# A hand-written drain for the attention stage of a gated attention and mixture-of-experts block, with a second bank for the last batch

## The chip, the core and the metric

The kernel runs on one core of a Trainium2 chip. The metric is the device time of one execution in microseconds (us), and shorter is better. Five engines work side by side and meet through semaphores: TensorE (PE in the rows, with its weight loads as PEld), VectorE (DVE), ScalarE (ACT), GpSimd (POOL), and SyncE (SP), which only issues transfers here.

## The reference

The block takes 16 batches of 128 tokens by 128 channels. It does cross-attention from a memory with 16 heads of 8 channels, adds the result through a gate, and then runs a routed feed-forward layer with 16 experts, of which each token uses 4.

```python
x = x + tanh(g_xattn) * xattn(ctx, layernorm(x), bias, seq_len)   # 16 heads of 8, softmax over 128 keys
h = layernorm(x)
xn = h * rsqrt(mean(h * h) + EPS) * norm_scale
logits = xn @ wg + bg                                  # 16 experts
vals, idx = top_k(logits, 4); gates = softmax(vals)    # spread back over the 16 experts
hid = xn @ w1[e] + b1[e]                               # 256 columns: a even, b odd
a = min(hid[::2], 7); b = clip(hid[1::2], -7, 7)
s = a * sigmoid(1.702 * a) * (b + 1)
x = x + tanh(g_ffn) * (h + sum_e gate[e] * (s @ w2[e] + b2[e]))
```

## The kernel before, in words

Each engine has its own instruction stream, written by hand. The order on an engine is the order of the code, and nothing reorders it. Two stages follow one another.

The **attention stage** handles one batch per step, as a pipeline over the engines. `run_batches` calls the same `step(b, ...)` on each engine for b = 0 to 18, and in a step the parts of several batches stand side by side: the logits of batch b+1, the exponentials of batch b, the weighted values and the output of batch b-1 (`weighted_values`, `evacuate_pv`, `attention_T`, and on VectorE `denominators`, `attention`, `add_attention` and the statistics), the second normalisation of batch b-2 (`norms` on GpSimd, `token_norm` on VectorE) and the transposition and routing of batch b-3 (`token_T`, `tokens`, `route`, `tokens_lo`). From step 14 on there is less and less to start. Steps 15 to 18 are the drain: the same step function runs with most of its parts left out. All weighted values and their transposed form use one PSUM bank, bank 6 (`p_pv`, `p_attT`, `p_att`), so `weighted_values(b)` waits for `x1_ready` of the batch before, that is for `add_attention(b-1)`.

The **gates** are worked out in two parts (`PARTS`): the first twelve batches in the drain, the last four behind it. `gate_logits`, `largest_gates`, `softmax_gates` run on VectorE; `exponentials` on ScalarE; `gates_T` transposes the gates on TensorE; `evacuate_gates` and `gate_rows_out` copy them out. The halves of the gates in 16 bits (`gst`, a cast and a subtraction) are made on VectorE.

The **expert stage** goes over four groups of four batches (512 columns) and, in each, over 16 experts. Per expert TensorE does `up` (two halves, three products each), for the first eight `spread_gate`, and `down` three experts later. ScalarE does the SiLU and a copy of the hidden values in 16 bits (`hidden_hi`), VectorE a clip (L918), the gated product (L923, L928) and the hidden value (L938), GpSimd the low half (L434). In group 0 the weights of each expert are also split into high and low halves: `expert_hi` on ScalarE, `expert_lo` on GpSimd (w1) and on VectorE (w2). `EARLY_EXPERTS` says how many experts are split ahead of group 0; the rest follow inside it, that many experts ahead.

Of the kernel before, what the change touches and what calls it, by code (L numbers as in the profile page):

```python
# [15 lines left out]
ALU = mybir.AluOpType  # L16
# [9 lines left out]
GROUP = 4  # L26
# [16 lines left out]
EARLY_EXPERTS = 4  # L43
# [7 lines left out]
def flamingo_block(nc, x, ctx_mem, seq_len, g_xattn, g_ffn, key_bias, norm_scale, wg, bg, w1, b1, w2, b2, out):  # L51
# [4 lines left out]
    with ExitStack() as stack:  # L56
# [9 lines left out]
        def ring(name, shape, dt=F32, slots=2):  # L66
# [100 lines left out]
        p_att = bank[6][:, 2 * S:4 * S].rearrange("p (h x) -> p h x", h=H)  # L167
        p_xnT = bank[7][:, 0:S]
# [15 lines left out]
        id_zero, id_ready, iota_ready, sel_step, gT_zero, dve_const, kx_ready, tanh_ready, tg_ready, kx_set = sems(  # L184
            "id_zero id_ready iota_ready sel_step gT_zero dve_const kx_ready tanh_ready tg_ready kx_set")
# [21 lines left out]
        gate_in = [sem(f"gate_in{slot}") for slot in range(GATE_SLOTS)]  # L207

# [40 lines left out]

        def max_row(i):  # L250

            return (i + 2) % NB
# [90 lines left out]
        def _(pool):  # L343
# [64 lines left out]
            def step(b, half, par, exists):  # L408
# [11 lines left out]
                if at_step(b, B + 1):  # L420
                    for e in range(EARLY_EXPERTS // 2):
                        expert_lo(e)
                if at_step(b, B + 2):
                    for e in range(EARLY_EXPERTS // 2, EARLY_EXPERTS):
                        expert_lo(e)

            run_batches(pool, step)

            def group(n, first):
                for e in range(E):  # L430
# [5 lines left out]
                    if first and e + EARLY_EXPERTS < E:  # L436
                        expert_lo(e + EARLY_EXPERTS)

# [4 lines left out]
        def _(act):  # L443
# [38 lines left out]
            def evacuate_pv(b):  # L482
# [4 lines left out]
                nc.scalar.activation(pvs[:, :, :], p_pv, ACT.Copy).then_inc(pvs_ready, 1)  # L487
# [54 lines left out]
            def step(b, half, par, exists):  # L542
# [15 lines left out]
                if at_step(b, B):  # L558
                    exponentials(0)
                if at_step(b, B + 1):  # L560
                    act.wait_ge(w1_in, 16)
                    act.wait_ge(w2_in, 16)
                    for e in range(EARLY_EXPERTS // 2):
                        expert_hi(e)
                if at_step(b, B + 2):
                    gate_rows_out(0)
                    for e in range(EARLY_EXPERTS // 2, EARLY_EXPERTS):
                        expert_hi(e)
# [4 lines left out]

            exponentials(1)

# [62 lines left out]
        def _(dve):  # L638
# [63 lines left out]
            def denominators(b, par):  # L702

                dve.wait_ge(attT_done, b + 1)
                nc.vector.reciprocal(rden[par][:, :], p_att[:, :, DH]).then_inc(rden_ready, 1)

            def attention(b, par):
                dve.wait_ge(rden_ready, b + 1)
# [497 lines left out]
```

## Time and profile before

| | |
|---|---|
| time, median of 3 runs (lowest to highest) | 277.88 us (277.26 to 281.78) |
| the profiled execution: its own time, and its span | 279.87 us, 277.9 us |
| busy share of the span: TensorE, VectorE, ScalarE, GpSimd | 85%, 83%, 74%, 50% |
| mean granted TensorE clock | 0.95 |
| chain that ended last: TensorE, VectorE, GpSimd, ScalarE | 42%, 39%, 6%, 3% |

The busy shares are means over the two stages and the drain between them, and these have different limits. The span is the part of the execution that the rows cover; about 2 us of its own time lie around it. The expert stage's first VectorE instruction starts at 138.55 us.

### The profile page before, as it was taken

What the parts mean: (1) busy time and instruction counts of PE and PEld (TensorE: products, weight loads), DVE (VectorE), ACT (ScalarE), POOL (GpSimd) and SP (SyncE); (2) the same over time, 40 slices, a digit from 0 to 9 for tenths busy, and PEclk for the clock granted to TensorE, in tenths of its full rate; (3) what the DMA queues carried; (4) which work ended last, traced back from release to release, by engine and by line L of the source; (5) the groups of instructions that cost most, each with busy time, mean ns of one, the idle gap of its engine ahead of it and who ended that gap; (6) DMA issues with size and microseconds to landing.
All of it is one profiled execution on the core that took longest, in us unless ns stands there. A gap on an engine that the chain in (4) does not pass through costs nothing.

```text
span 277.9 us, 5952 instructions
## 1 busy us (share of the span) xinstructions
PE 237.4 (85%) x2023; PEld 120.9 (44%) x2023; DVE 231.4 (83%) x604; ACT 206.3 (74%) x417; POOL 138.0 (50%) x202
## 2 busy tenths in 40 slices
PE   0579888888888888483979999999999999999982
PEld 0335545555555555352524433344444444444430
DVE  5864899989999998558799999979997898988981
ACT  3544788888888887443879885888888879878870
POOL 2951344444444443133457776645654655655561
PEclk9999999999999999555699999999999999999999
DMA  3557900000000000000039564453533464853201
GB/s 66 169 141 187 334 24 2 4 4 0 2 2 4 4 0 2 0 4 0 10 87 144 83 118 126 141 142 113 153 126 141 119 153 137 146 134 122 69 0 38
DMA packets 19021, 22.59 MB, mean 81 GB/s; under 512 B 2816, under 2 KB 11312, under 8 KB 18992
## 3 DMA queue, kind: packets, MB, share of 16 engines
q1 hardware_dynamic: 18416, 22.21, 31.3%
q8 instruction: 16, 0.26, 0.4%
q14 instruction: 13, 0.11, 0.1%
q10 hardware_dynamic: 576, 0.01, 0.1%
HBM read 21.03 MB, written 1.18 MB: 80 GB/s over the span
## 4 chain that ended last, share of the span: by engine, by line
PE 42%; DVE 39%; issue 8%; POOL 6%; ACT 3%; DMA 1%; POOLq 0%; DVEq 0%; ACTq 0%
PE bank L1110 10%; PE bank L1112 10%; PE bank L1111 10%; DVE bank L690 10%; DVE bank L918 4%; DVE q2T L738 2%; PE bank L985 2%; PE bank L1011 2%; POOL hidl L434 2%; PE bank L1051 2%; DVE x1s L717 2%; DVE gated L923 2%; DVE bank L709 2%; POOL sel L404 1%; DVE xn L675 1%
## 5 line engine op out<-in xcount | busy, mean ns | idle before, releaser
L434 POOL TENSOR_TENSOR hidl<-hid,hidh 128x512 f16<-128x512 f32 x64 | 73.4, 1159 | 54.5 <-ACT hidh L581 54.5
L1110 PE MATMUL bank<-xh,w1h 128*128 128x512 f16 x128 | 49.3, 385 | 1.8 <-DVE hid L938 1.8
L581 ACT ACTIVATE hidh<-hid 128x512 f16<-128x512 f32 x64 | 40.0, 626 | 13.9 <-DVE hid L938 13.5
L1111 PE MATMUL bank<-xh,w1l 128*128 128x512 f16 x128 | 49.0, 383 | 0.0
L1112 PE MATMUL bank<-xl,w1h 128*128 128x512 f16 x128 | 49.0, 383 | 0.0
L479 ACT ACTIVATE prob<-bank 128x512 f32<-128x512 f32 x64 | 38.0, 593 | 14.6 <-PE bank L996 14.3
L690 DVE TENSOR_REDUCE bank<-bank 128x4 f32<-128x512 f32 x64 | 43.7, 689 | 3.9 <-PE bank L975 3.9
L614 ACT ACTIVATE bank<-bank,b1a 128x512 f32<-128x512 f32 x56 | 36.6, 654 | 8.2 <-PE bank L1112 7.9
L928 DVE SCALAR_TENSOR_TENSOR gated<-bank,call 128x512 f32<-128x512 f32 x56 | 38.1, 681 | 1.4 <-ACT bank L614 1.4
L918 DVE TENSOR_SCALAR bank<-bank,b1b 128x512 f32<-128x512 f32 x46 | 34.5, 749 | 0.0
L938 DVE SCALAR_TENSOR_TENSOR hid<-bank,gated 128x512 f32<-128x512 f32 x46 | 31.8, 691 | 1.6
L359 POOL TENSOR_TENSOR rs<-v,neg_half 128x2 f32<-128x2 f32 x16 | 11.2, 700 | 39.9 <-DVE v L733 39.9
L1051 PE MATMUL bank<-idh 128*128 128x512 f16 x98 | 28.4, 410 | 0.0
L996 PE MATMUL bank<-q2T,kqT 29*128 29x128 f16 x256 | 22.7, 233 | 5.7 <-DVE q2T L738 5.7
L1110 PE MATMUL bank<-hidh,w2h 128*128 128x512 f16 x64 | 24.4, 381 | 3.0 <-POOL hidl L434 2.9
L1011 PE MATMUL bank<-prob,vst 128*32 128x128 f32 x512 | 23.2, 306 | 2.7 <-issue 1.0
L1111 PE MATMUL bank<-hidh,w2l 128*128 128x512 f16 x64 | 24.3, 379 | 0.0
L1112 PE MATMUL bank<-hidl,w2h 128*128 128x512 f16 x64 | 24.3, 379 | 0.0
L354 POOL TENSOR_TENSOR rs<-rs,neg_half 128x1 f32<-128x1 f32 x16 | 8.8, 551 | 30.2 <-DVE rs L660 30.1
L975 PE MATMUL bank<-kqT 27*128 27x128 f16 x256 | 21.1, 232 | 2.5 <-DVE bank L690 1.4
L1110 PEld LDWEIGHTS bank<-xh,w1h 128*128 128x128 f16 x128 | 12.8, 100 | 20.4 <-DVE hid L938 3.4
L474 ACT ACTIVATE kqT<-bank 128x1024 f16<-128x1024 f16 x16 | 16.4, 1024 | 7.0 <-PE bank L964 7.0
(137 smaller groups left out, 433.4 us busy)
## 6 DMA issues: line engine op xcount, KB each, us to landing
call<-gates_dram SPq DMA_DIRECT2D x56, 256.0 KB, 3.4
call<-in_ctx_dram SPq DMA_DIRECT2D x16, 128.0 KB, 2.2
w1f<-in_L_ffn_w_dram SPq DMA_DIRECT2D x1, 2048.0 KB, 9.9
xall<-in_x_dram SPq DMA_DIRECT2D x16, 64.0 KB, 2.2
out_dram<-outb SPq DMA_DIRECT2D x4, 256.0 KB, 3.7
gates_dram<-gate_rows SPq DMA_DIRECT2D x16, 8.0 KB, 1.4
b2r<-in_L_ffn_b_dram SPq DMA_DIRECT2D x2, 8.0 KB, 3.0
len_i<-in_itok_Bx_dram ACTq DMA_DIRECT2D x1, 8.0 KB, 3.1
```

The lines of the kernel that those rows point to most:

```text
L434: nc.gpsimd.tensor_tensor(hidl[e % HID_SLOTS][:, :], hid[k % RING][:, :], hidh[e % HID_SLOTS][:, :], ALU.subtract).then_inc(hidl_ready, 1)
L479: nc.scalar.activation(prob[par][:, i, :, :].rearrange("p j s -> p (j s)"), p_exp[i % 2][:, :], ACT.Exp).then_inc(prob_ready, 1)
L581: nc.scalar.activation(hidh[e % HID_SLOTS][:, :], hid[k % RING][:, :], ACT.Copy).then_inc(hidh_ready, 1)
L614: nc.scalar.activation(target[:, :], p_ha(k)[:, :], ACT.Silu, bias=b1a[:, e:e + 1], scale=ALPHA / W_SCALE).then_inc(silu_ready, 1)
L690: nc.vector.tensor_reduce(p_mx[:, max_row(i):H:NB], p_max[i % 2][:, :].rearrange("p (j s) -> p j s", s=S), AX_X, ALU.max).then_inc(max_rea ...
L918: nc.vector.tensor_scalar(p_hb(k)[:, :], p_hb(k)[:, :], b1b[:, e:e + 1], W_SCALE * (1.0 - LIMIT), ALU.add, ALU.max).then_inc(lin_ready, 1)
L928: nc.vector.scalar_tensor_tensor(gated[par][:, :], p_ha(k)[:, :], SILU_CAP, gates, ALU.min, ALU.mult).then_inc(gated_ready, 1)
L938: nc.vector.scalar_tensor_tensor(hid[k % RING][:, :], p_hb(k)[:, :], W_SCALE * (1.0 + LIMIT), gated[par][:, :], ALU.min, ALU.mult).then_in ...
L1051: nc.tensor.matmul(p_spare, idh[:, :], idh[:, :].unsqueeze(1).to_broadcast([S, NB, S]), start=True, stop=True)
L1110: nc.tensor.matmul(dst, wh, ah, start=start, stop=False)
L1111: nc.tensor.matmul(dst, wl, ah, start=False, stop=False)
L1112: return nc.tensor.matmul(dst, wh, al, start=False, stop=stop)
```

## The change

`run_batches` ends after step 14 on every engine. What steps 15 to 18 did is written out by hand per engine. The last batch's values get a bank of their own: `pv_bank(b)` gives bank 4 for batch 15, and its `weighted_values` no longer wait for `x1_ready` of batch 14. The work on the gates is cut into smaller functions and placed between the batches' steps; the second part's marks and sums go into group 0 behind its experts 0 and 2. The cast and the subtraction that make `gst` move from VectorE to GpSimd (`split_gates`). `up(0, 0)` moves ahead of the last two routings and of `gates_T`. `EARLY_EXPERTS` falls from 4 to 3, so inside group 0 thirteen experts are split and not twelve. The wait for the last `res` moves from ahead of group 0 to `finish(0)`.

```diff
-EARLY_EXPERTS = 4
+EARLY_EXPERTS = 3
...
+        def pv_bank(b):
+
+            return (l_pv, l_attT, l_att) if b == B - 1 else (p_pv, p_attT, p_att)
...
-            for b in range(B + 3):
+            for b in range(B - 1):
                 peeled(b)
```

On GpSimd:

```diff
+            def split_gates(part):
+
+                r = PARTS[part]
+                pool.wait_ge(gate_ready, part + 1)
+                nc.gpsimd.tensor_copy(gst[:, r, 0:E], gate[:, r, :]).then_inc(ghi_ready, 1)
+                pool.wait_ge(ghi_ready, part + 1)
+                nc.gpsimd.tensor_tensor(gst[:, r, E:2 * E], gate[:, r, :], gst[:, r, 0:E], ALU.subtract).then_inc(gst_ready, 1)
...
+            tokens_lo(B - 3, 1)
+            expert_lo(0)
+            rescaling(B - 2, 0)
+            norms(B - 1, 1)
+            rescaling(B - 1, 1)
+            tokens_lo(B - 2, 0)
+            split_gates(0)
+            expert_lo(1)
+            tokens_lo(B - 1, 1)
+            expert_lo(2)
...
+                    if first and e == LAST_GATES - 2:
+                        split_gates(1)
```

On ScalarE:

```diff
+            exponentials(0)
+            tokens(B - 3, 1)
+            residual(B - 3, 1)
+            evacuate_pv(B - 1)
+            expert_hi(0)
+            tokens(B - 2, 0)
+            expert_hi(1)
+            residual(B - 2, 0)
+            tokens(B - 1, 1)
+            expert_hi(2)
             exponentials(1)
+            residual(B - 1, 1)
+            gate_rows_out(0)
```

On VectorE:

```diff
+            largest_gates(0)
+            token_norm(B - 3, 1)
+            shifted_gates(0)
+            marked_gates(0)
+            batch_out(B - 2, 0)
+            token_norm(B - 2, 0)
+            batch_out(B - 1, 1)
+            summed_gates(0)
+            token_norm(B - 1, 1)
+            softmax_gates(0)
+            expert_lo(0)
+            evacuate_gates(0)
             gate_logits(1)
             largest_gates(1)
...
+            shifted_gates(1)
+            expert_lo(1)
+            evacuate_gates(1)
+            expert_lo(2)
...
                     if first and e + EARLY_EXPERTS < E:
                         expert_lo(e + EARLY_EXPERTS)
+                    if first and e == 0:
+                        marked_gates(1)
+                    if first and e == 2:
+                        summed_gates(1)
+                        softmax_gates(1)
...
-            dve.wait_ge(res_ready, B)
```

On TensorE:

```diff
-                    if not early(b, 1):
+                    if 0 < b < B - 1:
                         pe.wait_ge(x1_ready, b)
...
+            token_T(B - 2, 0)
+            pe.wait_ge(xl_ready, GROUP)
+            up(0, 0)
+            route(B - 2, 0)
+            token_T(B - 1, 1)
+            pe.wait_ge(gst_ready, 1)
+            gates_T(0)
+            route(B - 1, 1)
+            gates_T(1)
```

`batch_out(b)` is the six VectorE steps from `denominators` to `token_variances`. `summed_gates` holds the selection and the sum of the softmax, `softmax_gates` the reciprocal and the product.

TensorE in the drain, from `token_T(12)` to the transposed values of batch 15, before. L1031 is `token_T`, L1011 the weighted values, L996 the shifted logits, L1020 `attention_T` and L1035 `route`; the number behind a name is its buffer:

```order
L1031 MATMUL bank7<-idf,xn0 128x128
L1011 MATMUL bank6<-prob0,vst0 32x128 x8
L996 MATMUL bank2<-q2T1,kqT1 128x128 x4
L1011 MATMUL bank6<-prob0,vst0 32x128 x8
L996 MATMUL bank3<-q2T1,kqT1 128x128 x4
L1020 MATMUL bank6<-idf,pvs 128x4x32 x2
L1035 MATMUL bank7<-wgs,xnT0 128x16
L1031 MATMUL bank7<-idf,xn1 128x128
L1011 MATMUL bank6<-prob1,vst1 32x128 x16
L1020 MATMUL bank6<-idf,pvs 128x4x32 x2
```

The same stretch in the changed kernel, where these lines are L1097, L1077, L1062, L1086 and L1101:

```order
L1077 MATMUL bank6<-prob0,vst0 32x128 x8
L1062 MATMUL bank2<-q2T1,kqT1 128x128 x4
L1097 MATMUL bank7<-idf,xn0 128x128
L1077 MATMUL bank6<-prob0,vst0 32x128 x8
L1062 MATMUL bank3<-q2T1,kqT1 128x128 x4
L1086 MATMUL bank6<-idf,pvs 128x4x32 x2
L1101 MATMUL bank7<-wgs,xnT0 128x16
L1077 MATMUL bank4<-prob1,vst1 32x128 x8
L1097 MATMUL bank7<-idf,xn1 128x128
L1077 MATMUL bank4<-prob1,vst1 32x128 x8
L1086 MATMUL bank4<-idf,pvs 128x4x32 x2
L1101 MATMUL bank7<-wgs,xnT1 128x16
```

The weighted values of batch 14 stand ahead of `token_T(12)` instead of behind it, and those of batch 15 go to bank 4, in two halves around `token_T(13)`.

VectorE in the drain, from the twelve batches' largest gates (MAX) through the marks (MATCH_REPLACE) to the steps of a batch's output (`rden` to `v2`), before; the `xn` rows are `token_norm`:

```order
L761 MAX top8<-lg 128x8 x12
L763 TENSOR_TENSOR below<-lg,top8 128x192
L765 COPY top4<-top8 128x12x4
L767 MATCH_REPLACE marked<-top4,lg 128x20 x12
L675 TENSOR_SCALAR xn0<-x1s0,mv2_0,rs2_0 128x128
L705 RECIPROCAL rden1<-bank6 128x16
L709 TENSOR_TENSOR bank6<-bank6,rden1 128x16x8
L717 SCALAR_TENSOR_TENSOR x1s1<-bank6,tg,xall 128x128
L722 BN_STATS st2_1<-x1s1 128x6
L728 BN_AGGR mv2_1<-st2_1 128x2
L733 SCALAR_TENSOR_TENSOR v2_1<-var_scale,mv2_1,var_shift 128x2
L675 TENSOR_SCALAR xn1<-x1s1,mv2_1,rs2_1 128x128
```

The same stretch in the changed kernel:

```order
L799 MAX top8<-lg 128x8 x12
L713 TENSOR_SCALAR xn1<-x1s1,mv2_1,rs2_1 128x128
L805 TENSOR_TENSOR below<-lg,top8 128x192
L807 COPY top4<-top8 128x12x4
L812 MATCH_REPLACE marked<-top4,lg 128x20 x12
L743 RECIPROCAL rden0<-bank6 128x16
L748 TENSOR_TENSOR bank6<-bank6,rden0 128x16x8
L756 SCALAR_TENSOR_TENSOR x1s0<-bank6,tg,xall 128x128
L761 BN_STATS st2_0<-x1s0 128x6
L767 BN_AGGR mv2_0<-st2_0 128x2
L772 SCALAR_TENSOR_TENSOR v2_0<-var_scale,mv2_0,var_shift 128x2
L713 TENSOR_SCALAR xn0<-x1s0,mv2_0,rs2_0 128x128
```

The block from MAX to MATCH_REPLACE stood between the outputs of batch 14 and batch 15, and now stands ahead of both.

GpSimd at the end of the drain, before: `rs2` is `norms`, `rescale` is `rescaling`, `xl` is `tokens_lo`, `w1l` is `expert_lo`:

```order
L359 TENSOR_TENSOR rs2_1<-v2_1,neg_half 128x2
L366 TENSOR_SCALAR rescale1<-rs2_1,tg 128x1
L367 TENSOR_SCALAR rescale1<-mv2_1,rs2_1,neg_tg 128x1
L384 TENSOR_TENSOR xl<-xnT0,xh 128x128
L392 TENSOR_TENSOR w1l<-w1s0,w1h 128x256
L392 TENSOR_TENSOR w1l<-w1s1,w1h 128x256
L384 TENSOR_TENSOR xl<-xnT1,xh 128x128
L392 TENSOR_TENSOR w1l<-w1s0,w1h 128x256
L392 TENSOR_TENSOR w1l<-w1s1,w1h 128x256
```

The same stretch in the changed kernel, which begins behind the first `w1l`:

```order
L369 TENSOR_TENSOR rs2_1<-v2_1,neg_half 128x2
L376 TENSOR_SCALAR rescale1<-rs2_1,tg 128x1
L377 TENSOR_SCALAR rescale1<-mv2_1,rs2_1,neg_tg 128x1
L394 TENSOR_TENSOR xl<-xnT0,xh 128x128
L436 CAST gst<-gate 128x12x16
L438 TENSOR_TENSOR gst<-gate,gst 128x12x16
L402 TENSOR_TENSOR w1l<-w1s1,w1h 128x256
L394 TENSOR_TENSOR xl<-xnT1,xh 128x128
L402 TENSOR_TENSOR w1l<-w1s0,w1h 128x256
```

Two instructions on `gst` are new here, with the second and third `w1l` and the last `xl` queued behind them; the fourth `w1l` has left the stretch.

## Rows read from the trace of the kernel before

**Rows 1.** Busy time by stretch (us): PE, PEld, DVE, ACT, POOL, clock.

```profile
113.60:121.20 7.60, 4.80 (x53) 3.09 (x54) 2.21 (x9) 3.50 (x9) 1.77 (x4) 0.50 0.01 2
...
138.50:175.00 36.50, 33.87 (x154) 13.25 (x152) 35.95 (x63) 28.71 (x69) 24.96 (x27) 1.00 0.58 111
...
175.00:207.00 32.00, 31.75 (x148) 14.11 (x147) 28.82 (x45) 27.37 (x46) 18.55 (x17) 1.00 0.46 135
```

**Rows 2.** VectorE in order of time: start, length, idle before and its releaser.

```profile
114.22 0.35 DVE L717 SCALAR_TENSOR_TENSOR x1s<-bank,tg,xall 128x128 f32<-128x128 f32 x1
...
115.22 0.22 DVE L733 SCALAR_TENSOR_TENSOR v<-var_scale,mv,var_shift 128x2 f32<-128x2 f32 x1
...
116.51 0.35 DVE L745 TENSOR_TENSOR lg<-bank,bgs 128x192 f32<-128x192 f32 x1
...
121.25 0.26 DVE L705 RECIPROCAL rden<-bank 128x16 f32<-128x16 f32 x1 [4.39 <-PE bank L1020]
...
123.02 1.01 DVE L761 MAX8 top<-lg 128x8 f32<-128x16 f32 x12
...
126.74 0.25 DVE L705 RECIPROCAL rden<-bank 128x16 f32<-128x16 f32 x1
...
129.39 0.34 DVE L675 TENSOR_SCALAR xn<-x1s,mv,rs 128x128 f32<-128x128 f32 x1 [0.81 <-POOL rs L359]
...
134.41 0.41 DVE L788 COPY gT<-bank 32x512 f16<-32x512 f16 x1 [0.88 <-ACT gate_rows L518]
...
137.20 0.22 DVE L774 SCALAR_TENSOR_TENSOR chosen<-marked,expo 128x64 f32<-128x64 f32 x1
...
138.18 0.20 DVE L779 CAST gst<-gate 128x64 f16<-128x64 f32 x1
...
139.21 0.68 DVE L923 SCALAR_TENSOR_TENSOR gated<-silu,bank 128x512 f32<-128x512 f32 x1
```

**Rows 3.** TensorE in order of time, same columns.

```profile
117.01 0.45 PE L1031 MATMUL bank<-idf,xn 128*128 128x128 f32 x1 [2.65 <-DVE lg L745]
...
117.39 1.08 PE L1011 MATMUL bank<-prob,vst 128*32 128x128 f32 x16
...
118.94 1.08 PE L1011 MATMUL bank<-prob,vst 128*32 128x128 f32 x16
...
120.52 0.69 PE L1020 MATMUL bank<-idf,pvs 128*128 128x128 f32 x2
...
121.29 0.45 PE L1031 MATMUL bank<-idf,xn 128*128 128x128 f32 x1
...
131.79 1.46 PE L1041 MATMUL bank<-idh,gst 128*32 128x128 f16 x12 [1.52 <-DVE gst L780]
...
136.83 0.61 PE L1110 MATMUL bank<-xh,w1h 128*128 128x512 f16 x1
...
137.26 0.40 PE L1111 MATMUL bank<-xh,w1l 128*128 128x512 f16 x1
```

**Rows 4.** ScalarE in order of time, same columns.

```profile
134.02 0.26 ACT L518 ACTIVATE gate_rows<-bank 128x128 f32<-128x128 f32 x1
...
136.25 1.28 ACT L614 ACT_TABLE_LOAD   x1
...
137.55 0.69 ACT L614 ACTIVATE silu<-bank,b1a 128x512 f32<-128x512 f32 x1
```

**Rows 5.** GpSimd by line and shape, whole span: count, busy, mean ns, idle before.

```profile
L434 POOL TENSOR_TENSOR hidl<-hid,hidh 128x512 f16<-128x512 f32 x64 | 73.4, 1159 | 54.5 <-ACT hidh L581 54.5
...
L384 POOL TENSOR_TENSOR xl<-xnT,xh 128x128 f16<-128x128 f32 x16 | 6.8, 427 | 1.2 <-ACT xnT L505 1.2
```

**Rows 6.** First expert group: a VectorE group, then single rows of VectorE and GpSimd.

```profile
L751 DVE SCALAR_TENSOR_TENSOR w2l<-w2f,w2h 128x128 f16<-128x128 f32 x12 | 5.2, 430 | 0.0
...
142.71 0.58 DVE L751 SCALAR_TENSOR_TENSOR w2l<-w2f,w2h 128x128 f16<-128x128 f32 x1
...
142.47 0.68 POOL L392 TENSOR_TENSOR w1l<-w1s,w1h 128x256 f16<-128x256 f32 x1
```

More of the change, by code:

```diff
@@ L572, in _ @@
             run_batches(act, step)
+            weights(B - 1, 1, 0)
+            values(B - 1, 1)
+            weights(B - 1, 1, 1)
+            tokens(B - 4, 0)
+            weights(B - 1, 1, 2)
+            evacuate_pv(B - 2)
+            weights(B - 1, 1, 3)
+            act.wait_ge(w1_in, 16)
+            act.wait_ge(w2_in, 16)
+            exponentials(0)
[8 more added lines that the diff above has]
+            expert_hi(2)
             exponentials(1)
+            residual(B - 1, 1)
+            gate_rows_out(0)
             def hidden_hi(n, e):
@@ L761, in largest_gates, with shifted_gates @@
                     last = nc.vector.max(top8[:, b, :], lg[:, b, 0:E])
-                link(last)
-                nc.vector.tensor_tensor(below[:, r, :], lg[:, r, 0:E], top8[:, r, 0:1].to_broadcast(shape),
+                last.then_inc(top_ready, 1)
+            def shifted_gates(part):
+                r = PARTS[part]
+                dve.wait_ge(top_ready, part + 1)
+                nc.vector.tensor_tensor(below[:, r, :], lg[:, r, 0:E], top8[:, r, 0:1].to_broadcast([S, r.stop - r.start, E]),
@@ L764, in largest_gates, with marked_gates @@
                                         ALU.subtract).then_inc(below_ready, 1)
-                link(nc.vector.tensor_copy(top4[:, r, 0:TOP], top8[:, r, 0:TOP]))
-                for b in batches:
+                nc.vector.tensor_copy(top4[:, r, 0:TOP], top8[:, r, 0:TOP]).then_inc(top4_ready, 1)
+            def marked_gates(part):
+                dve.wait_ge(top4_ready, part + 1)
+                for b in range(B)[PARTS[part]]:
                     last = nc.vector.match_replace(marked[:, b, :], top4[:, b, :], lg[:, b, :], BIG)
-                link(last)
+                last.then_inc(marked_ready, 1)
@@ L770, in softmax_gates @@
             def softmax_gates(part):
                 r = PARTS[part]
-                shape = [S, r.stop - r.start, E]
-                dve.wait_ge(expo_ready, part + 1)
-                link(nc.vector.scalar_tensor_tensor(chosen[:, r, :], marked[:, r, 0:E], BIG / 2, expo[:, r, :],
-                                                    ALU.is_ge, ALU.mult))
-                link(nc.vector.tensor_reduce(gsum[:, r], chosen[:, r, :], AX_X, ALU.add))
-                link(nc.vector.reciprocal(grec[:, r], gsum[:, r]))
@@ L884, in step @@
                     add_attention(b - 1, 1 - par)
+                if at_step(b, B - 2):
+                    gate_logits(0)
                 if exists(-1):
@@ L1123, in up @@
                     product(dst[:, :], w1h[:, w], w1l[:, w], xh[:, at(n, N)], xl[:, at(n, N)], True, True).then_inc(done, 1)
+            b = B - 1
+            for i in (0, 1):
+                shifted_logits(b, 1, i)
+            weighted_values(b - 1, 0, (0, 1))
+            shifted_logits(b, 1, 2)
+            token_T(B - 4, 0)
+            weighted_values(b - 1, 0, (2, 3))
+            shifted_logits(b, 1, 3)
+            attention_T(b - 1)
+            route(B - 4, 0)
+            weighted_values(b, 1, (0, 1))
+            token_T(B - 3, 1)
+            weighted_values(b, 1, (2, 3))
+            attention_T(b)
+            route(B - 3, 1)
+            token_T(B - 2, 0)
[7 more added lines that the diff above has]
+            gates_T(1)
             def spread_gate(n, e):
```

90 lines of the change are left out of this document (41 added, 49 removed).

## The prediction

> **What bounds the kernel now.** I read the stretches first, then each engine in order of time, then the groups of GpSimd and of the first expert group. Between 113.6 and 121.2 us no engine is full: TensorE is busy 4.80 of 7.60 us and VectorE 2.21, at half of TensorE's clock [rows 1]. That is the drain, and it goes on to 139.21, where the first gated product starts [rows 2]. From 138.5 to 175 (expert group 0) VectorE is busy 35.95 of 36.50 us; from 175 to 207 TensorE is, 31.75 of 32.00 [rows 1]. So group 0 goes at VectorE's pace and the later groups at TensorE's. Neither has slack in which time won earlier could be lost, and a microsecond won ahead of 139.21 reaches the end, less what is put into VectorE's stream of group 0 in return.
>
> The drain itself is a chain. TensorE stands 2.65 us ahead of `token_T(12)` until the logits `lg` are there, with the weighted values of batch 14 queued behind it [rows 3]. VectorE then stands 4.39 us until those values come back transposed [rows 2]. Then the twelve-batch block of largest gates and marks takes VectorE from 123.02 to 126.74 (with one `token_norm` in it), between the outputs of batch 14 and batch 15. Two more waits of VectorE are 0.81 us for GpSimd's `rs` at 129.39 and 0.88 us for ScalarE's `gate_rows` at 134.41 [rows 2].
>
> **The change part by part.** I lay the new order out on the clock of the old trace. It is the same up to 114.57, where `add_attention(13)` ends (114.22 plus 0.35) [rows 2].
>
> *Values of batch 14.* They now wait for that end alone and start at 114.67 and not at 117.39. TensorE's steps keep their length: values and shifted logits 1.55 (117.39 to 118.94), `token_T` 0.38 (117.01 to 117.39), values and logits again up to `attention_T` 1.58 (118.94 to 120.52) [rows 3]. `attention_T(14)` starts at 114.67 + 3.51 = 118.18, and VectorE can use it 0.73 later, as now (120.52 to 121.25) [rows 2, 3], at 118.9.
>
> *The block of marks.* VectorE ends the variances of batch 13 at 115.22 + 0.22, plus 0.28 for `gate_logits(0)`, now ahead of them (0.35 long [rows 2], and the next row may start a little before its end): 115.7. The block, with the same `token_norm` in it, is 3.72 (123.02 to 126.74) [rows 2]. So the outputs of batch 14 start at 119.4 and not 121.25; the block ends last, 0.5 after the transposed values. The 4.39 us of waiting are filled by it. From the start of an output to the `token_norm` behind it are 2.65 (126.74 to 129.39, the 0.81 for GpSimd in it) [rows 2], so `token_norm(14)` is at 122.05.
>
> *Bank 4 for batch 15.* TensorE goes on 0.77 after the start of `attention_T(14)` (120.52 to 121.29) [rows 3], at 118.95. Two halves of the values at about 1.05 (1.08 long) and `token_T(13)` at 0.38 end at 121.4; ScalarE's copy takes 0.50 (from the values' end at 118.94 + 1.08 to 120.52); then 0.73 as above [rows 3]. The output of batch 15 starts at 122.65 and not at 126.74, and `token_norm(15)` at 125.3 and not at 129.39. In bank 6 these values would have had to wait for `add_attention(14)`, the third of an output's six steps, and so half of 1.77 (121.25 to 123.02) [rows 2] behind 119.4, at 120.3: the bank is worth up to 1.3 us.
>
> *Gates of the first part.* From `token_norm(15)` to the transposes of `gst` there are 2.40 now (129.39 to 131.79) [rows 2, 3], for `token_norm` and six steps on VectorE. Selection and sum move into the wait for GpSimd, which hides them; `token_norm`, reciprocal and product remain, three of seven instructions, 1.0: gates ready at 126.3. The cast and subtraction on GpSimd have no row. 192 elements lie between `xl` with 128 (0.43) [rows 5] and `w1l` with 256 (0.68) [rows 6]: 0.86 to 1.36 for the two, I take 1.1, because 192 is the middle. GpSimd's last `rescale` and `xl` stand ahead of them, and add about 0.2. Transposes at 127.7, 4.1 earlier. `expert_lo(1)`, `expert_lo(2)` and the last `xl` are queued behind the split; `up(0, 1)` needs the first of these at about 132, so that is covered. Were the cover gone, the price is one `w1l`, 0.68.
>
> *From the transposes to the first gated product.* Eight of the twelve transposes (of 1.46) are 1.0 [rows 3]: 128.7. VectorE's copy of them, twice as wide as the 0.41 one, 0.7; then the second part's logits, maxima and shift, and ScalarE's exponentials. From the copy at 134.41 to the table load at 136.25 that is 1.84 with the 0.41 copy in it [rows 2, 4]: ready at 130.8. ScalarE then does the last residual and `gate_rows` (0.26 for the second of its two copies) [rows 4], together 0.8: 131.6. The table load (1.28) and SiLU (0.69) follow, and both are now on the path, because ScalarE comes to them last: gated product at 133.6, 5.6 us before 139.21. `up(0, 0)`, early, is long done; TensorE's transposes and `spread_gate(0, 0)` end under the table load.
>
> The load is now exposed, so its price counts: 1.28, with the SiLU 0.02 behind it [rows 4]. The Trainium skill (ScalarE: Activation LUTs, section What ACT_TABLE_LOAD costs) gives 1283 ns for the load and adds about 1380 ns of draining, about 2.66 us for a switch. The row agrees on the load and shows no draining. With it the gated product would be at 135.0 and the time at 276.2; as the row speaks against it, it gets no chance beyond that of the second rival, which covers this time.
>
> *Given back in group 0.* VectorE's stream gets the marks of four batches, a third of a block of 3.72 that holds more than marks (at most 1.24; I take 0.65), and the softmax, 0.98 (137.20 to 138.18) [rows 2]. A thirteenth `w2l` is 0.43 [rows 6]; that it is one fewer ahead of the group gains nothing, as VectorE waits there. The two-input steps among these can meet GpSimd: `w2l` at 142.71 took 0.58 and ended 0.14 after a `w1l` of GpSimd that began before it [rows 6]. From nothing to 0.68 each for two steps; I take 0.3, since the mean `w2l` is 0.43 and most steps are short. The Trainium skill (GPSIMD Engine Reference, section Specifications) says that GpSimd's SBUF interfaces are shared with VectorE and that instructions with two SBUF inputs contend. The row agrees. TensorE at half clock takes 0.43 a product (136.83 to 137.26) [rows 3]: `spread_gate` and six products are 3.0 an expert, and VectorE's pace with everything added is about that, so `up(0, 2)` is late by some 0.2. Sum: 0.65 + 0.98 + 0.43 + 0.3 + 0.2 = 2.56.
>
> Gain: 5.6 - 2.5 = 3.1 us. The profiled execution would go from 279.87 to 276.8 (its span from 277.9 to 274.8). The median, 277.88, happens to be the span, 2.0 below that execution; the same 3.1 gives **274.8 us**.
>
> **The rivals.**
>
> *The clock comes back inside the drain.* The products' length falls from 0.61 to 0.40 at 137.26, after TensorE has run on without a gap from 131.79 [rows 3]. The new order lets it run almost without a gap from 114.67 to 121.4. For it: that is longer. Against: from 117.01 to 121.29 it also ran on, and stayed at 1.2 GHz. Halved, transposes, `spread_gate` and the first `up` give 1.0 + 0.5, and the copies come 0.4 sooner: about 1.9 more, 272.9.
>
> *The gain is eaten in group 0.* Up in group 0 needs the low half of its weights, now made only three experts ahead: a `hidl` of 1.16 [rows 5], `w1l` of 0.68 [rows 6], and 6 products at 0.22 to 0.43 fill 3.1 to 4.4 of the two experts, 4.7, that VectorE takes meanwhile (its 35.95 over sixteen, less than 2.3 each) [rows 1]. There is slack at the full clock, little at half. With GpSimd's split of the second part in this loop, 0.5 at one expert, and both contended steps at 0.68, 1.5 to 2 more are lost: 276.5.
>
> *Slower: the half clock stays on into group 0.* TensorE has about 2 us of idle time ahead of `spread_gate(0, 0)`, just before the load rises. At half clock an expert with its `down` is ten products of 0.43, 4.3, against VectorE's 2.3: 2.0 lost each. From the second such expert the gain is gone, and from the fifth the kernel is over 2% slower. Against it: the run of products that follows has no gap, and such a run raised the clock at 137.26. Two to four experts: 279.
>
> *It doesn't do what it says.* If the output of batch 15 waits for something else, bank 4 buys nothing: 1.3 back, 276.1, inside the forecast's own range.
>
> **How the numbers follow.** Forecast with its bounds (GpSimd's split 0.3 either way, contention 0 to 1.36, marks up to 1.24, `up` 0 to 0.4), 273.6 to 276.3: 0.70. Clock early, 272 to 273.6: 0.12. Eaten, 276.3 to 277.6: 0.13. Slower, above: 0.05. For 8 in 10 the range takes the forecast and most of the two beside it: 272.2 to 277.4. Two per cent, about what a measurement of this kernel can tell from no change, are 5.6 us: faster needs 272.3, which is the early clock with the cheap ends of the split and of the contention (0.3 each), 0.06, and 0.02 for the scatter of the runs; slower needs 283.4, more than half of the slower rival, 0.03; within, 0.89.
>
> **What would show it.** Right: values of batch 14 at 114.7, VectorE's output of batch 14 right behind the marks, `gst` on GpSimd ready near 127.6, VectorE waiting for SiLU ahead of the first gated product near 133.6, group 0 about 2.5 us longer than now. Wrong: the table load not last, the first `down` at half clock, or VectorE waiting for `up` in group 0 behind `w1l`.

## The result, and the profile after

The changed kernel takes 278.11 us (median of 15 runs, 275.38 to 280.33), the kernel before 279.63 in 15 runs beside it (277.26 to 281.78). The ratio is 0.9943, 95% interval 0.9916 to 0.997: faster by some 1.5 us, well within 2%. Forecast were 274.8 us with a range of 272.2 to 277.4, so the time lies outside. Executions of either kernel fall mostly on two levels about 2 us apart (before, 277.3 to 277.9 and 279.3 to 279.8), and the three runs known ahead gave a median on the lower one, so kernels are compared below by stretches of their traces, which leave out the part that makes the levels.

Of the 4.1 us between the spans of the two profiled executions (277.9 and 273.8), 2.60 lie ahead of anything the change moves. `add_attention(13)`, the last step that both orders share, ends at 114.57 before [rows 2] and at 111.97 (111.62 plus 0.35) after. From that end I measure three stretches: **A**, to the first gated product; **B**, to the first gated product of group 1; **C**, to the end of the span.

| kernel | A | B | C | sum |
|---|---|---|---|---|
| before | 24.64 | 36.22 | 102.47 | 163.33 |
| changed | 18.92 | 39.26 | 103.65 | 161.83 |
| difference | -5.72 | +3.04 | +1.18 | -1.50 |

The drain won what was forecast (5.6), group 0 gave back 3.04 where 2.5 were forecast, and the later groups, of which the prediction expected nothing, gave back 1.18. First the drain: VectorE after, in order of time (start, length, idle before and its releaser).

```profile
111.62 0.35 DVE L756 SCALAR_TENSOR_TENSOR x1s<-bank,tg,xall 128x128 f32<-128x128 f32 x1
111.89 0.35 DVE L784 TENSOR_TENSOR lg<-bank,bgs 128x192 f32<-128x192 f32 x1
...
112.89 1.01 DVE L799 MAX8 top<-lg 128x8 f32<-128x16 f32 x12
...
116.34 0.26 DVE L743 RECIPROCAL rden<-bank 128x16 f32<-128x16 f32 x1
...
120.21 0.26 DVE L743 RECIPROCAL rden<-bank 128x16 f32<-128x16 f32 x1 [0.77 <-PE bank L1086]
...
122.91 0.35 DVE L713 TENSOR_SCALAR xn<-x1s,mv,rs 128x128 f32<-128x128 f32 x1 [0.20 <-POOL rs L369]
...
126.36 0.68 DVE L838 COPY gT<-bank 32x1024 f16<-32x1024 f16 x1 [2.33 <-PE bank L1107]
...
128.99 0.41 DVE L838 COPY gT<-bank 32x512 f16<-32x512 f16 x1 [0.84 <-ACT gate_rows L546]
...
130.89 0.69 DVE L985 SCALAR_TENSOR_TENSOR gated<-silu,bank 128x512 f32<-128x512 f32 x1 [0.62 <-ACT silu L652]
```

The 4.39 us in which VectorE stood for batch 14's values [rows 2] are gone: the `MAX8` block now begins at 112.89, and batch 14's outputs follow it at 116.34 with no wait. Batch 15's start 3.87 later; the distance was 5.49 (121.25 to 126.74) [rows 2]. TensorE and GpSimd after:

```profile
112.08 1.08 PE L1077 MATMUL bank<-prob,vst 128*32 128x128 f32 x16 [0.32 <-issue]
...
115.62 0.69 PE L1086 MATMUL bank<-idf,pvs 128*128 128x128 f32 x2
...
125.29 1.03 PE L1107 MATMUL bank<-idh,gst 128*32 128x128 f16 x8 [0.88 <-POOL gst L438]
```
```profile
124.27 0.34 POOL L436 CAST gst<-gate 128x192 f16<-128x192 f32 x1
124.68 0.55 POOL L438 TENSOR_TENSOR gst<-gate,gst 128x192 f16<-128x192 f32 x1
```

The values of batch 14 start 0.11 after `add_attention(13)` ends, where they waited behind the logits and `token_T(12)` [rows 3]. The two halves of the gates take GpSimd 0.96 from the first start to the last end.

Then group 0. These are TensorE's waits after from 125 to 172 us (us in all, count, longest), and the same of the kernel before from 138 to 178, the first two lines of each.

```profile
PE bank L1170 <- POOL w1l L402: 2.7, 5, 0.8
PE bank L1107 <- POOL gst L438: 2.0, 2, 1.1
```
```profile
PE bank L1110 <- DVE hid L938: 1.8, 2, 1.3
PE bank L1110 <- POOL hidl L434: 0.7, 2, 0.4
```

L1170 (L1110 before) is the line of the first product of every three, in `up` and in `down` alike; the rows that read `xh` are those of `up`. Before, no product waited for a weight. After, five wait for GpSimd's low halves of `w1`, and one block of transposes in mid-group for the split of the second part's gates:

```profile
134.89 0.39 PE L1170 MATMUL bank<-xh,w1h 128*128 128x512 f16 x1 [0.42 <-POOL w1l L402]
...
143.79 0.39 PE L1170 MATMUL bank<-xh,w1h 128*128 128x512 f16 x1 [0.84 <-POOL w1l L402]
...
146.60 0.40 PE L1107 MATMUL bank<-idh,gst 128*32 128x128 f16 x4 [1.13 <-POOL gst L438]
...
165.99 0.39 PE L1170 MATMUL bank<-xh,w1h 128*128 128x512 f16 x1 [0.36 <-POOL w1l L402]
```

The wait at 146.60 reaches VectorE, which has this one wait for `up` in the whole group:

```profile
149.21 0.76 DVE L980 TENSOR_SCALAR bank<-bank,b1b 128x512 f32<-128x512 f32 x1 [0.67 <-PE bank L1172]
```

The last of TensorE's four rows above, at 165.99, is the first product of `up(0, 15)`. VectorE starts the gated product of that expert at 168.17 after:

```profile
168.17 0.68 DVE L990 SCALAR_TENSOR_TENSOR gated<-bank,call 128x512 f32<-128x512 f32 x1
```

So at the end of group 0 TensorE is 2.18 us ahead of VectorE. Before, the same two rows stood at 169.04 and 173.44, 4.40 ahead:

```profile
169.04 0.38 PE L1110 MATMUL bank<-xh,w1h 128*128 128x512 f16 x1
```
```profile
173.44 0.68 DVE L928 SCALAR_TENSOR_TENSOR gated<-bank,call 128x512 f32<-128x512 f32 x1
```

The wait at 165.99 is for the end of a queue on GpSimd. There the `w1l` of expert 15 stands behind the `hidl` of expert 12, which waits for ScalarE's copy of VectorE's hidden values of that expert:

```profile
164.15 1.16 POOL L460 TENSOR_TENSOR hidl<-hid,hidh 128x512 f16<-128x512 f32 x1 [0.69 <-ACT hidh L619]
165.27 0.67 POOL L402 TENSOR_TENSOR w1l<-w1s,w1h 128x256 f16<-128x256 f32 x1
```

So with `EARLY_EXPERTS` at 3 `up` can't get further ahead of VectorE than three experts less such a queue; at 4 it is one expert more, and before, no `up` waited for it. The loss shows at the start of group 1: from its first to its fifth gated product are 7.75 us after and 6.61 before, 1.14 of the 1.18 in C, and behind that the two kernels keep the same distances within 0.03. A larger lead isn't worth its whole length: before, TensorE waited another 0.61 for `hidl` between 169 and 180, and after, not at all in that place.

By stretch after (length, then busy time of TensorE, weight loads, VectorE, ScalarE, GpSimd, then the granted clock), to be held against [rows 1]:

```profile
113.00:120.00 7.00, 6.50 (x69) 4.18 (x66) 5.35 (x46) 4.29 (x14) 3.06 (x6) 0.50 0.01 4
...
130.00:170.00 40.00, 35.47 (x154) 13.97 (x153) 38.05 (x75) 31.32 (x74) 26.09 (x30) 0.97 0.51 104
170.00:202.00 32.00, 32.00 (x151) 14.48 (x149) 27.73 (x44) 26.72 (x46) 18.28 (x16) 1.00 0.43 131
```

The drain is filled (VectorE 5.35 of 7.00 us; before, as far behind `add_attention(13)`, from 115.60 to 122.60, it was 1.82) but still granted 0.50, the lower of the clock's two levels, 1.2 GHz. In group 0 VectorE is the fuller engine with 38.05 of 40.00; in the groups behind it TensorE is busy all of the time.

### The profile page after: what moved, and what is told of

It is laid out like the page before. It is cut to its first block, busy times and chain, and to the rows that moved or that the text cites. A ratio compares the mean times of both kernels' runs of the same rounds, so it can differ in the third digit from the quotient of the medians.

```text
span 273.8 us, 5953 instructions
## 1 busy us (share of the span) xinstructions
PE 236.4 (86%) x2023; PEld 120.3 (44%) x2023; DVE 230.1 (84%) x600; ACT 206.3 (75%) x417; POOL 138.7 (51%) x206
## 3 DMA queue, kind: packets, MB, share of 16 engines
HBM read 21.03 MB, written 1.18 MB: 81 GB/s over the span
## 4 chain that ended last, share of the span: by engine, by line
PE 48%; DVE 32%; POOL 7%; issue 6%; ACT 3%; DMA 1%; POOLq 0%; DVEq 0%
PE bank L1170 12%; PE bank L1172 12%; PE bank L1171 12%; DVE bank L728 11%; PE bank L1077 2%; DVE q2T L777 2%; PE bank L1051 2%; POOL hidl L460 2%; DVE bank L980 2%; PE bank L1117 2%; DVE x1s L756 2%; DVE bank L748 1%; POOL sel L414 1%; DVE st L688 1%; DVE kst L721 1%
## 5 line engine op out<-in xcount | busy, mean ns | idle before, releaser
L1170 PE MATMUL bank<-xh,w1h 128*128 128x512 f16 x128 | 49.6, 388 | 3.9 <-POOL w1l L402 3.1
L1117 PE MATMUL bank<-idh 128*128 128x512 f16 x98 | 27.5, 399 | 0.0
L1062 PE MATMUL bank<-q2T,kqT 29*128 29x128 f16 x256 | 22.0, 228 | 5.7 <-DVE q2T L777 5.7
L1170 PE MATMUL bank<-hidh,w2h 128*128 128x512 f16 x64 | 24.3, 380 | 1.9 <-POOL hidl L460 1.9
L1077 PE MATMUL bank<-prob,vst 128*32 128x128 f32 x512 | 22.4, 296 | 2.4 <-issue 0.7
L1170 PEld LDWEIGHTS bank<-xh,w1h 128*128 128x128 f16 x128 | 12.6, 99 | 24.3 <-POOL w1l L402 7.6
L1041 PE MATMUL bank<-kqT 27*128 27x128 f16 x256 | 20.5, 226 | 2.5 <-DVE bank L728 1.4
```

The costliest lines, as they stand in the source:

```text
L1117: nc.tensor.matmul(p_spare, idh[:, :], idh[:, :].unsqueeze(1).to_broadcast([S, NB, S]), start=True, stop=True)
L1170: nc.tensor.matmul(dst, wh, ah, start=start, stop=False)
```

## The experiments

**Theory T**: beside what the change puts into VectorE's stream, TensorE loses time in group 0 to GpSimd, to the late split of the second part's gates and to low halves of `w1` made three experts ahead and not four, and lost lead of TensorE is paid in group 1. **Rival V**: all of it is VectorE's stream (marks, softmax, a thirteenth `w2l`). **Rival H**: the half clock at the start of group 0. All stretches are listed here, with the median and the ratio to runs of the kernel before on the same chip (95% interval); the stretches are one profile's, but where an edit doesn't reach they repeat within 0.1, as C shows. The sums and the ratios agree within the intervals for every kernel but e7, which is 1.9% below the kernel before by its sum and 1.34% by its times (0.91 to 1.77), so its gain is shown by the stretches alone.

| kernel | A | B | C | sum | us | ratio |
|---|---|---|---|---|---|---|
| changed | 18.92 | 39.26 | 103.65 | 161.83 | 278.11 | 0.9943 (0.9916 to 0.997) |
| e1_early4 | 18.92 | 39.43 | 102.48 | 160.83 | 276.91 | 0.9886 (0.9843 to 0.993) |
| e2_split1early | 18.92 | 38.21 | 103.66 | 160.79 | 276.92 | 0.9891 (0.9851 to 0.9932) |
| e3_onebank | 19.85 | 39.27 | 103.66 | 162.78 | 279.26 | 0.9985 (0.9948 to 1.0021) |
| e4_splitdve | 18.40 | 39.54 | 104.40 | 162.34 | 278.02 | 0.9944 (0.9907 to 0.9981) |
| e5_both | 18.92 | 37.98 | 102.52 | 159.42 | 273.82 | 0.9856 (0.9808 to 0.9905) |
| e6_marks | 18.91 | 36.63 | 103.62 | 159.16 | 275.52 | 0.987 (0.983 to 0.991) |
| e7_all | 19.32 | 36.20 | 102.53 | 158.05 | 274.46 | 0.9866 (0.9823 to 0.9909) |
| e8_clock | 17.63 | 39.27 | 103.68 | 160.58 | 275.29 | 0.991 (0.9865 to 0.9954) |
| e9_before_early3 | 24.62 | 36.42 | 103.64 | 164.68 | 281.04 | 1.0074 (1.0028 to 1.0119) |
| e10_all_clock | 18.46 | 36.19 | 102.53 | 157.18 | 273.27 | 0.9809 (0.9754 to 0.9864) |
| e11_warm | 18.45 | 36.20 | 102.49 | 157.14 | 272.89 | 0.9805 (0.9765 to 0.9845) |

**e1_early4**: four experts' weights ahead again.

```diff
-EARLY_EXPERTS = 3
+EARLY_EXPERTS = 4
...
             expert_lo(2)
+            expert_lo(3)
```

(On GpSimd and VectorE; on ScalarE `expert_hi(3)` behind `expert_hi(2)`.)

> The changed kernel, but with four experts' weights split ahead of group 0 again: the fourth is made in waits of the drain on ScalarE, GpSimd and VectorE. Stretches: A from the end of add_attention(13) to the first gated product (24.64 before, 18.92 in the changed kernel), B from there to the first gated product of group 1 (36.22, 39.26), C to the end (102.47, 103.65). Theory T: in group 0 TensorE now waits for GpSimd's w1l (2.7 us in five waits), runs late and pays for it in B and C. Then those waits fall under 0.5, A stays within 0.3, B + C lose 1.2 to 1.9, and the time goes from 278.1 to about 276.6. Rival V: group 0 is paced by VectorE's stream alone, and TensorE's waits are slack. Then only one w2l leaves the group: B + C lose 0.4, 277.7.

C falls by 1.17, to what it was before, and the sum by 1.00, a little under what T gave. No wait for `w1l` is left among TensorE's longest in group 0, but the block of transposes takes over part of the place:

```profile
149.39 0.40 PE L1110 MATMUL bank<-idh,gst 128*32 128x128 f16 x4 [2.12 <-POOL gst L438]
```

It waits 2.12 where it waited 1.13: TensorE comes to it sooner, and it was the later of two limits. VectorE stands 1.0 for `up` in two waits of the group, where it stood 0.67 in one, and B doesn't fall.

**e2_split1early**: the split of the second part, on GpSimd, two experts earlier.

```diff
-                    if first and e == LAST_GATES - 2:
+                    if first and e == LAST_GATES - 4:
                         split_gates(1)
```

> The changed kernel, but GpSimd makes the second part's gst behind expert 2 and not behind expert 4, in a wait of 2.17 us. T: TensorE's wait of 1.13 for gst ahead of the second transposes goes, B + C lose 0.5 to 1.1, 277.3. V: VectorE's stream is unchanged, so B + C stay within 0.2, 278.1.

B falls by 1.05, nearly the 1.13 of the wait, which is gone from TensorE's list, and C stays at the value for three early experts. VectorE's 0.67 of waiting is gone too, and a `w2l` behind it takes 0.28 and no longer 0.58. V had no place for this.

**e3_onebank**: the last batch's values back in the bank of the others.

```diff
-            return (l_pv, l_attT, l_att) if b == B - 1 else (p_pv, p_attT, p_att)
+            return p_pv, p_attT, p_att
...
-                    if 0 < b < B - 1:
+                    if b > 0:
```

> The changed kernel with batch 15's values in bank 6 again, waiting for add_attention(14). If the bank is on the path, as the prediction had it, the values of batch 15 start 0.8 to 1.3 later and A grows by as much, to 19.7 to 20.2, with the time at about 279.1. If ScalarE's or TensorE's order sets that place anyway, A stays at 18.9 and the time at 278.1.

A grows by 0.93 and nothing else changes. VectorE now stands ahead of batch 15's outputs for longer than the 0.77 above:

```profile
121.79 0.26 DVE L743 RECIPROCAL rden<-bank 128x16 f32<-128x16 f32 x1 [1.80 <-PE bank L1086]
```

**e4_splitdve**: both splits on VectorE, right behind the softmax that they belong to.

```diff
-            split_gates(0)
...
-                    if first and e == LAST_GATES - 2:
-                        split_gates(1)
...
             softmax_gates(0)
+            halves_gates(0)
...
                         softmax_gates(1)
+                        halves_gates(1)
```

> The changed kernel with the cast and the subtraction of both gate parts on VectorE, as before. Price of the move in the drain: from the gates to the transposes it is 1.46 with GpSimd; on VectorE 0.26 + 0.36 and the handover are 0.7. So A loses 0.7, to 18.2, if gst is the last thing TensorE waits for there. T: the wait of 1.13 in group 0 goes too, and B + C lose 0.3 to 0.8 though VectorE gets 0.43 more; together about 276.9. V: B + C grow by 0.4; together about 277.8.

A falls by 0.52: GpSimd's slower halves cost that in the drain. But B grows by 0.28 where T let it fall, so T's time was missed. VectorE at the second part's gates shows why:

```profile
138.51 1.15 DVE L826 TENSOR_TENSOR gate<-chosen,grec 128x64 f32<-128x64 f32 x1
139.69 0.56 DVE L832 CAST gst<-gate 128x64 f16<-128x64 f32 x1
140.29 0.22 DVE L834 TENSOR_TENSOR gst<-gate,gst 128x64 f16<-128x64 f32 x1
```

The cast takes 0.56 where it took 0.20 [rows 2], and the product ahead of it 1.15 where the changed kernel's takes 0.85. Both end just behind a step of GpSimd that ran beside them: the product 0.08 after a `hidl`, the cast 0.04 after a `w1l`. With the subtraction and 0.36 more of waiting for `up`, the first four experts are 1.31 longer (12.41 between gated products, 11.10 after); the next four, without the wait for GpSimd's split, are 1.04 shorter (9.67 for 10.71). The 0.75 in C is no work: up to the last expert the gated products keep the changed kernel's distances within 0.02, the last store is issued 100.98 us behind the first gated product of group 1 where it was 100.96, and it takes 3.0 to land where it took 2.3. Without that landing the edit is worth 0.52 less 0.28, too little for the times to show.

**e5_both**: e1 and e2 together.

```diff
-EARLY_EXPERTS = 3
+EARLY_EXPERTS = 4
...
-                    if first and e == LAST_GATES - 2:
+                    if first and e == LAST_GATES - 4:
```

> The changed kernel with both single steps: four experts split ahead, and the second gst behind expert 2. Apart, each took 1.0 off the way from add_attention(13) to the end (161.83 in the changed kernel, 160.83 and 160.79), one in C (103.65 to 102.48), one in B (39.26 to 38.21). If they are two separate waits of TensorE for GpSimd (T), they add: A 18.9, B 37.4 to 38.4, C 102.5, way 159.0 to 159.8, about 276.0. If they are one slack shared with VectorE's stream (V), the second one buys nothing: way 160.8, 276.9.

The sum falls by 2.41, where the two alone add up to 1.00 + 1.04: with both, no wait stands in for the one removed.

**e6_marks**: marks, sums and softmax of the second part in the drain and not in group 0, its split on GpSimd ahead of the group too.

```diff
             shifted_gates(1)
-            expert_lo(1)
+            marked_gates(1)
             evacuate_gates(1)
+            summed_gates(1)
+            softmax_gates(1)
+            expert_lo(1)
...
-                    if first and e == 0:
-                        marked_gates(1)
-                    if first and e == 2:
-                        summed_gates(1)
-                        softmax_gates(1)
```

> The changed kernel, three experts early, with the marks and the softmax of the second part in VectorE's waits ahead of group 0 (0.84 for gate_rows, 0.62 for SiLU) and its gst on GpSimd ahead of the group too. V: VectorE's stream of group 0 is 2.2 shorter and the 1.05 of the gst wait goes as well: A up to 0.5 longer, B 36.5 to 37, way about 159.5. T: TensorE's waits for w1l stay and hold the group: B falls by the 1.05 of gst and some tenths, to 37.5 to 38.2, C stays at 103.6 or grows, way 160.3 to 161.

Against e2, which already has the early split, B falls by 1.58, and A is what it was (18.91): in the drain these steps lie in VectorE's waits for `gate_rows`, the table load and SiLU, in group 0 they cost their length. This part of the loss is V's.

**e7_all**: e1 and e6 together, so only the drain of the change is left.

```diff
-EARLY_EXPERTS = 3
+EARLY_EXPERTS = 4
...
             softmax_gates(1)
             expert_lo(1)
             expert_lo(2)
+            expert_lo(3)
```

> Four experts early and the marks, softmax and gst of the second part ahead of group 0. T and V both: nothing that the change put into group 0 is left there, so B is near 36.2 or below, as before the change (36.22), C 102.5, A 18.9 to 19.4: way 157.6 to 158.6, time about 274.5 to 275.5. If the half clock at the start of the group is what holds it (H), B stays above 37.

B is 36.20 and C 102.53, the values before (36.22 and 102.47); the 0.43 between e6 and e7 in B is one `w2l`, as priced. A costs 0.40 more than the changed kernel's.

**e8_clock**: the changed kernel with 25 more spare products on TensorE (`keep_clock`: products whose result nothing reads), 7 in step 14 and 18 in the drain, some of them into the free bank 1.

```diff
-                keep_clock(4 if exists(2) else 0)
+                keep_clock(4 if exists(2) or at_step(b, B - 2) else 0)
...
+            keep_clock(2, d_spare)
             weighted_values(b - 1, 0, (0, 1))
...
             token_T(B - 1, 1)
+            keep_clock(4, d_spare)
             pe.wait_ge(gst_ready, 1)
```

> The changed kernel with twenty-five spare products of TensorE in step 14 and in the waits of the drain, where it runs at half clock from 108.6 to 132.6 now. H: if the clock stays up, the transposes, up(0) and up(1) halve: A 0.5 to 1.5 shorter, B 0.5 to 1.4 shorter, time 276 to 277. If spare products delay TensorE's steps and the clock falls all the same, A is up to 1.5 longer, 279. If TensorE's clock isn't on the path in either place, both stay within 0.3.

The clock holds through the drain:

```profile
107.00:113.00 6.00, 5.33 (x77) 2.97 (x75) 5.17 (x19) 3.38 (x8) 1.57 (x5) 1.00 0.00 0
113.00:120.00 7.00, 5.12 (x69) 3.05 (x69) 5.84 (x47) 4.54 (x15) 3.73 (x8) 1.00 0.01 4
120.00:128.00 8.00, 5.83 (x37) 3.04 (x35) 4.73 (x21) 4.52 (x16) 4.86 (x11) 1.00 0.00 0
```

A falls by 1.29; B (39.27) and C (103.68) don't move, although group 0 now starts at 2.4 GHz. So H falls: the half clock cost 1.3 us in the drain and nothing behind it.

**e9_before_early3**: the kernel before, with three early experts alone.

```diff
-EARLY_EXPERTS = 4
+EARLY_EXPERTS = 3
```

> The kernel before with one edit: three experts' weights split ahead of group 0 and not four. T: the lost lead over TensorE costs by itself, without the new drain: A (24.64) up to 0.5 shorter, as ScalarE, GpSimd and VectorE do one expert less there, B (36.22) 0.2 to 0.9 longer, C (102.47) 1.0 to 1.3 longer, as in the changed kernel (103.65); the way from add_attention(13) to the end, 163.33, becomes 164.0 to 165.0. V: only one w2l moves, out of A and into B, and C stays at 102.5: way 163.3.

C grows by 1.17 and B by 0.20, slower by 0.74% (interval 0.28 to 1.19). TensorE's waits of group 0 show it: `up` now waits for `w1l`, which it didn't in the kernel before. VectorE shows no wait there, so the price comes behind the group, as T has it.

```profile
PE bank L1110 <- POOL w1l L392: 2.9, 4, 1.5
```

**e10_all_clock**: e7 with the spare products of e8.

```diff
 # e7_all
+            keep_clock(2, d_spare)
             weighted_values(b - 1, 0, (0, 1))
...
+            keep_clock(6, d_spare)
```

> All of the second part ahead of group 0, four experts early, and the spare products that kept the clock up. If the terms are separate they add: A 19.32 - 1.3 = 18.0, B 36.2 or, as up(0) and up(1) are no longer slow, down to 35.0, C 102.5; way 155.5 to 156.8, time about 273. If the clock and TensorE's waits were one slack, A takes the 1.3 and B gives it back: way 158.

B and C are those of e7; A falls by 0.86 to 18.46. That is 0.43 less than in e8, for a reason that stays open.

**e11_warm**: e10 with eight spare products at the start of the attention stage.

```diff
+            keep_clock(3, w_spare)
             front_T(0, 0)
+            keep_clock(2, w_spare)
...
+            keep_clock(3, w_spare)
             shifted_T(0, 0)
```

> The same with eight more spare products in TensorE's waits before the first batch, between 6.9 and 14.5 us. In the traces so far the four-product spare block at 25 us takes 1.89 in some executions and 1.04 in others, and the way up to add_attention(13) differs by 2 to 2.6. If that is the first rise of the clock, it now comes before 20 us in every execution: the end of add_attention(13) goes from 112.0 to 114.5 down to about 110 to 111, the time to 271, and the two levels 2 us apart are gone. If not, the stretch and the levels stay.

What I wanted, a clock that rises before 20 us and stays, didn't come, and the time expected of it neither: `add_attention(13)` ended at 113.76. TensorE's four spare products of each later step show when the clock was up (1.06 for two is the lower level, 0.82 for three the higher, 1.89 for four the lower again):

```profile
9.15 1.06 PE L1117 MATMUL bank<-idh 128*128 128x512 f16 x2
...
12.78 0.82 PE L1117 MATMUL bank<-idh 128*128 128x512 f16 x3
...
16.33 1.89 PE L1117 MATMUL bank<-idh 128*128 128x512 f16 x4
...
25.09 1.89 PE L1117 MATMUL bank<-idh 128*128 128x512 f16 x4
...
28.53 0.82 PE L1117 MATMUL bank<-idh 128*128 128x512 f16 x3
```

It rose near 10 us, had fallen by 16.33 and was up again by 28.53. Even so, e11's six runs lie between 272.71 and 273.28, where e10's span 270.98 to 274.74. The kernels e10 and e11 (0.9809 and 0.9805) are the fastest versions, some 5 us below the kernel before; whether that is more than two per cent their intervals leave open.

## Why the prediction was right, and where it was wrong

**The drain: right, in order and in size.** Taking off the 2.60 us by which everything came early, the values of batch 14 were forecast at 112.07 and came at 112.08; the outputs of batch 14 at 116.8, came right behind the marks at 116.34; of batch 15 at 120.05, came at 120.21; `token_norm(15)` at 122.7, came at 122.91; the transposes at 125.1, came at 125.29; the first gated product at 131.0, came at 130.89. A fell by 5.72 for 5.6. The split on GpSimd took 0.96 for 1.1, inside its bounds. Bank 4 was "worth up to 1.3 us" and measured 0.93 (e3). The table load ended the chain, as the exposed step:

```profile
128.60 0.26 ACT L546 ACTIVATE gate_rows<-bank 128x128 f32<-128x128 f32 x1
128.88 1.28 ACT L652 ACT_TABLE_LOAD   x1
130.17 0.69 ACT L652 ACTIVATE silu<-bank,b1a 128x512 f32<-128x512 f32 x1
```

The load starts 0.02 after the copy ahead of it ends, and SiLU follows it within 0.02, so the time that the Trainium skill (ScalarE: Activation LUTs, section What ACT_TABLE_LOAD costs) adds for draining didn't come here either, now that the load is on the path; its 1283 ns for the load itself agree with the 1.28.

**The step that failed** is "Neither has slack in which time won earlier could be lost, and a microsecond won ahead of 139.21 reaches the end, less what is put into VectorE's stream of group 0 in return". Its first half held: e3 and e8 moved A by +0.93 and -1.29, and B and C by no more than 0.03. What failed is that only VectorE's stream of group 0 was charged. The step looked at the fuller engine of each stage alone. In group 0 TensorE, the less busy one, runs ahead of VectorE, by 4.40 us at the end, and group 1, which goes at TensorE's pace, uses that lead. Two edits made TensorE late, and neither was in the sum:

- Three early experts: priced as "one fewer ahead of the group gains nothing" on VectorE; on TensorE its price is the low halves of `w1` that `up` waits for. VectorE hardly notices in group 0 (B is 38.21 with three and 37.98 with four in e2 and e5, 36.42 and 36.22 in e9 and before), but the lead is halved and C is 1.17 to 1.18 longer. At `up(0, 15)` the lead is 4.40 or 4.41 in each of the six kernels with four early experts and 2.17 or 2.18 in each of the seven with three. Every kernel with four early experts has C between 102.47 and 102.53; all with three have 103.62 to 103.68, save e4 with its late store.
- The second part's split on GpSimd in the group: TensorE's block of transposes waited 1.13 for it, and that reached VectorE: 0.67 of waiting for `up` and a `w2l` that then met a step of GpSimd, 1.05 in B in all (e2). It left the lead at the end of the group as it was (2.17 in e2).

Both stood in the text as the rival that the gain is eaten in group 0, "made only three experts ahead" and "GpSimd's split of the second part in this loop", with 0.13. Its size, "1.5 to 2 more are lost", was near the 2.23 of the two; but it held both contended steps too, and its place for the first half was not right, since that comes out in group 1. It also looked for the waits at half clock, and they came at 2.4 GHz, up to `up(0, 15)`. I kept the chance low because GpSimd had slack on average over two experts (reckoned with 4.7 for them, where 35.95 over sixteen gives 4.5), and didn't ask which step of GpSimd stands behind which in its order. The sign of being wrong, VectorE waiting for `up` in group 0, came once, behind `gst` and not `w1l`.

**Mis-sized terms.** Marks, softmax and contention were 0.65 + 0.98 + 0.3 = 1.93 and measured 1.58 (e2 against e6). The `w2l` was 0.43 and measured 0.43 (e6 against e7). With the 1.05 of the split these make 3.06, and B grew by 3.04. The 0.2 for a late `up(0, 2)` at half clock wasn't there (e8: B unchanged). Contention itself is seen in the changed kernel as in e4's rows: the product that makes `gate` took 0.85 while GpSimd's `hidl` ran from 137.99 to 139.15:

```profile
137.68 0.21 DVE L819 SCALAR_TENSOR_TENSOR chosen<-marked,expo 128x64 f32<-128x64 f32 x1
...
138.39 0.85 DVE L829 TENSOR_TENSOR gate<-chosen,grec 128x64 f32<-128x64 f32 x1
```
```profile
137.99 1.16 POOL L460 TENSOR_TENSOR hidl<-hid,hidh 128x512 f16<-128x512 f32 x1 [0.39 <-ACT hidh L619]
```

It ended 0.09 after GpSimd's step did. That fits the sharing of SBUF interfaces in the Trainium skill (GPSIMD Engine Reference, section Specifications), as the row of the kernel before did [rows 6]. The sum of the miss: 1.05 + 1.18 not in it, less 0.35 and 0.2 overpriced and 0.12 more won in the drain, 1.56 us; 3.1 were forecast and 1.5 came. The bounds that the prediction lists for its terms add up to 274.0 to 276.95 and not to 273.6 to 276.3.

**The base.** Reckoned from 277.88, the median of three runs, the forecast was bound to be too low: from the 279.63 of fifteen runs the same 3.1 gives 276.5, and the range, moved up by as much, 274.0 to 279.2, would have held the time.

**The other rivals.** The clock didn't come back in the drain (granted 0.50 from 113 to 120); with spare products it does, for 1.29 and not the 1.9 given. The half clock reached into group 0 for its first products alone, not for the two to four experts of the rival: their starts are 0.43 apart through `up(0, 1)`, up to 132.02, and 0.22 from `up(0, 2)` at 132.80 on, and without that half clock B is the same (e8).

## What to carry to other kernels

Where the pace passes from one engine to another between stages, the lead that the second has gained by the end of the first is stored work: price an edit against both engines' streams, not only against the fuller one's, and compare the lead at the hand-over in both traces. An operation moved to an engine with idle time on average still costs its whole wait if the next stage's first consumer stands right behind it, so ask for each moved step who waits for it and what stands ahead of it in its new queue. When executions of a kernel fall on levels, compare stretches that begin behind the place where the levels arise, and take no base from three runs.

## What the runs showed of the hardware that was not expected

**The levels of the time go with TensorE's first rise of clock.** The block of four spare products in one early step is the sign. In the profiled execution of the kernel before it ran at the lower level, after the change, with the same program up to there, at the higher:

```profile
25.07 1.89 PE L1051 MATMUL bank<-idh 128*128 128x512 f16 x4
```
```profile
24.43 1.04 PE L1117 MATMUL bank<-idh 128*128 128x512 f16 x4
```

Of all profiles but e11's, those with 1.89 at that block (before, e1, e6, e10) end `add_attention(13)` at 114.4 to 115.6, those with 1.04 at 111.8 to 112.6. In e10, the last of all at 115.62, the next block of spare products is at the lower level too (1.46 for three at 29.00). That the point of the rise varies from run to run is also in the Trainium skill (TensorE: Matmul & The Clock Gate, Part 1); here it is worth 2 to 3 us. Why e11's early spare products bring six runs within 0.6 us, with the lasting rise no earlier than in the late executions, stays open.

**A few spare products hold the clock through a stage that is short of work**: granted 1.00 against 0.50 with 25 of them, for 1.29 us.
